# A gated attention layer on 8 cores: layer 1's weights loaded ahead of x, the first coupling periods written out, the gate of the last two chunks placed among the exps, and five V projections moved into the attention

**Trace summary.** How to read it: one execution, slowest core, us unless ns; L and a number is a source line. 1 busy time by engine, 2 the same in 40 slices (tenths; PEclk the granted TensorE clock), 3 DMA queues, 4 the chain that set the end, 5 groups by cost and what they waited for, 6 DMA issues and landing times.

```text
span 1532.9 us, 49645 instructions; the slowest of 8 cores (1528.3 to 1532.9 us)
## 1 busy us (share of the span) xinstructions
PE 1378.9 (90%) x18394; PEld 940.1 (61%) x18394; DVE 791.6 (52%) x1863; ACT 1332.8 (87%) x2009; POOL 49.9 (3%) x104
## 2 busy tenths in 40 slices
PE   1696799999999995999999999999999999999997
PEld 1585688888888863555755444565554444655554
DVE  2774687887878893222222333333333434434666
ACT  1355698988988874999999999999999999999998
POOL 2331000000000000000000000000000000000000
PEclk9998899999999997999999999999999999999999
DMA  8851013122121116311112112113321212222333
GB/s 177 226 163 42 26 57 111 56 73 94 57 103 65 56 56 152 91 33 33 34 47 57 43 44 64 44 43 64 78 61 54 64 53 57 71 64 73 111 106 113
DMA packets 122391, 115.58 MB, mean 75 GB/s; under 512 B 8368, under 2 KB 106928, under 8 KB 121776
## 3 DMA queue, kind: packets, MB, share of 16 engines
q1 hardware_dynamic: 118848, 101.26, 21.2%
q0 software_dynamic: 3312, 11.14, 4.6%
HBM read 89.96 MB, written 33.55 MB: 81 GB/s over the span
## 4 chain that ended last, share of the span: by engine, by line
PE 77%; DVE 7%; issue 5%; DMA 4%; ACT 4%; DVEq 2%; POOL 0%; SPq 0%; ACTq 0%; POOLq 0%
PE PS L747 20%; PE PS L765 18%; PE PS L513 14%; PE PS L529 11%; PE PS L613 9%; ACT PB L877 3%; DMA XT<-x 3%; PE PS L608 3%; PE PS L541 3%; DVE ACC L1375 3%; DMA XF<-x 1%; DVE SST L1393 1%; PE PS L483 1%; DVE QT L1229 0%; PE PS L554 0%
## 5 line engine op out<-in xcount | busy, mean ns | idle before, releaser
L877 ACT ACTIVATE PB<-PS 128x1024 bf16<-128x1024 f32 (+2 forms) x1088 | 906.8, 1037 | 9.6 <-PE PS L747 8.3
L747 PE MATMUL PS<-QT,KT 64*128 64x256 bf16 x3888 | 373.3, 273 | 39.4 <-ACT PB L877 21.3
L765 PEld LDWEIGHTS PS<-VB,PB 128*128 128x128 bf16 x7776 | 274.8, 97 | 167.6 <-issue 165.9
L765 PE MATMUL PS<-VB,PB 128*128 128x66 bf16 x7776 | 344.7, 194 | 24.8 <-DVE ACC L1375 23.4
L747 PEld LDWEIGHTS PS<-QT,KT 64*128 64x128 bf16 x3888 | 147.1, 94 | 265.8 <-issue 239.7
L513 PE MATMUL PS<-XB,W 128*128 128x256 bf16 x1536 | 207.8, 276 | 0.0
L529 PE MATMUL PS<-H,W 128*128 128x256 bf16 x1536 | 181.9, 276 | 10.4 <-ACT H L802 9.6
L1375 DVE COPY ACC<-PS 128x264 f32<-128x264 f32 x128 | 55.4, 432 | 228.6 <-PE PS L765 228.3
L529 PEld LDWEIGHTS PS<-H,W 128*128 128x128 bf16 x1536 | 150.1, 99 | 32.8 <-issue 14.6
L613 PE MATMUL PS<-XB,WQ 128*128 128x512 bf16 x512 | 154.4, 385 | 10.7 <-DVE VB L1225 7.8
L513 PEld LDWEIGHTS PS<-XB,W 128*128 128x128 bf16 x1536 | 150.2, 99 | 18.5
(11 more groups left out here) (98 smaller groups left out, 1177.6 us busy)
## 6 DMA issues: line engine op xcount, KB each, us to landing
XT<-x SPq DMA_DIRECT2D x32, 512.0 KB, 5.4
XF<-x SPq DMA_DIRECT2D x32, 512.0 KB, 5.5
g_s<-TY SPq DMA_DIRECT2D x32, 512.0 KB, 3.0
GS<-g_s SPq DMA_DIRECT2D x128, 128.0 KB, 2.5
XS<-x SPq DMA_DIRECT2D x128, 128.0 KB, 2.4
out<-SST SPq DMA_DIRECT2D x128, 128.0 KB, 1.8
WKV<-wkv POOLq DMA_DIRECT2D x8, 512.0 KB, 7.6
W<-w POOLq DMA_DIRECT2D x1, 2048.0 KB, 17.9
```

The lines of the kernel that those rows point to most:

```text
L747: x = TE.matmul(BANK[2 * (g % 3) + b % 2][:, (b // 2) * 256:(b // 2 + 1) * 256], KT[i][hh * 64:(hh + 1) * 64, (nt - KT0[i]) * 128:(nt - KT ...
L765: x = TE.matmul(BANK[6][:, (2 * hh + j) * VW:(2 * hh + j + 1) * VW], PB[g % NPB][:, col_of(b) + j * 128:col_of(b) + (j + 1) * 128], vbv[i] ...
L877: x = SE.activation(out=dst[:, k, t], in_=src[:, k, t], func=AF.Exp, bias=-MARGIN, scale=1.0 / 32.0)
```

**Starting point.**

| | us |
|---|---|
| median of 3 runs (1542.3 to 1544.22) | 1543.62 |
| the profiled execution's own time | 1534.47 |
| its span on the slowest core | 1532.9 |
| TensorE busy in the span | 1378.9 (90%) |
| ScalarE busy | 1332.8 (87%) |
| VectorE busy | 791.6 (52%) |
| GpSimd busy | 49.9 (3%) |

**Task.**

```python
def _L0_attn_ref(x, W_kqv):                    # 16 heads of 64, S = 4096, D = 1024
    kqv = x @ W_kqv.T
    k_, q_, v_ = jnp.split(kqv, 3, axis=-1)
    ...
    bias = alibi_slopes(H)[:, None, None] * rel.astype(jnp.float32)
    score = jnp.einsum('bhsd,bhnd->bhsn', q, k) / scale + bias[None]
    attn = jax.nn.softmax(score, axis=-1)
    out = jnp.einsum('bhsn,bhnd->bhsd', attn, v)
    ...
def _L0_ffn_ref(x, ...):                       # cn: 1024-1024-512-256-1, gc: 1024-512-256-1
    gf = _global_net(x.mean(axis=1, keepdims=True), ...)
    out = x
    for _ in range(3):
        tf = _coupling_net(out, ...)           # gelu layers, sigmoid at the end
        combined = 0.7 * gf + 0.3 * tf
        coupling = 0.1 + adaptive_range * (combined - 0.5) * 2.0
        out = out + coupling * _twist(out)
    return out

xn = _layernorm(x)
x = x + _L0_attn_ref(xn, W_kqv) * _silu(_L0_ffn_ref(xn, ...))
```

**Patch.**

- W1 is loaded in two parts by GpSimd at the start; x tiles from the fourth on wait for the first part. W2 to W4 are issued after the second pair of tiles' statistics, the global net's weights after the seventh pair's.
- `SPREAD` begins two tiles earlier, with one item behind each tile to the last.
- Periods 1 to 4 are written out, with layer 1 of chunk 3 among the first operations and another order of the same items.
- Between the stages stand 12 projections (8 K, 1 Q, 3 V). The other five V units of the first pair are planned into the first job of the attention, each due before the product that reads it.
- The gate of chunk 14 has its scaling at the exps of groups 8 and 9 and its tanh at those of 14 and 15; that of chunk 15 at 28, 29, 36 and 37. VectorE's parts are at groups 10, 16, 30 and 39 of its list. SyncE's loads of XF and stores of g are moved to fit.

```diff
--- before.py
+++ after.py
@@ -33,6 +33,7 @@
 PAIRS = [5, 7, 2, 6, 3, 1, 4, 0]
 STAGES = [((0, 0),), ((1, 0), (2, 0)), ((3, 0), (4, 0), (5, 4)), ((6, 0), (5, -12), (7, 0))]
 
+NV0 = 3
 BEFORE = {6: 0, 5: 1, 7: 1}
 NXT, NXN, NMV = 6, 8, 4
 NPB, NST, NACC = 4, 4, 4
@@ -40,6 +41,7 @@
 NEARLY = 3
 TZ = TE_ + 2
 E_LAST = NE - 1
+GATE_AT = (10, 16, 30, 39)
 
 
 
@@ -70,13 +72,15 @@
                 self.last[(i, c)] = len(self.groups) - 1
         self.jno = {x: n for n, x in enumerate(self.jobs)}
 
-        first, later = self.pair_units(0), []
-        self.n_early = len(first) - (NC - 1)
-        later += first[self.n_early:]
+
+        units = self.pair_units(0)
+        first = [u for u in units if u[0] == "K"] + [("Q", 0, 0)] + [u for u in units if u[0] == "V"][:NV0]
+        later = [u for u in units if u not in first]
+        self.n_early = len(first)
         for i in range(1, NP):
             later += self.pair_units(i)
         later.sort(key=lambda u: (self.window(u)[1], u[1], "KVQ".index(u[0]), u[2]))
-        self.units = first[:self.n_early] + later
+        self.units = first + later
         self.uidx = {u: r for r, u in enumerate(self.units)}
         self.pe, self.dve = [], []
         self.build()
@@ -91,6 +95,10 @@
 
         kind, i, c = u
         lo = (self.last[(BEFORE[i], NQ - 1)] + 2) // 2 + 1 if i in BEFORE else 0
+        if kind == "V" and i == 0:
+            g = min(g for g in range(self.first[(0, 0)], self.last[(0, 0)] + 1)
+                    if any(nt // 4 == c for _, nt, _ in self.groups[g][2]))
+            return 0, (g + 3) // 2 + 1
         return lo, self.first[(i, 2 * c if kind == "Q" else 0)] // 2 - 1
 
     def build(self):
@@ -130,7 +138,11 @@
 
 
         free, made, taken = 0.0, 0, 0
+        gates = [(through[g], 14, ("G", k)) for k, g in enumerate(GATE_AT)]
         for when, cost, op in urgent:
+            while gates and gates[0][0] < when:
+                free = max(free, gates[0][0]) + gates[0][1]
+                self.dve.append(gates.pop(0)[2])
             while made < taken and (when - free >= 8 or op == ("O", made + NACC)):
                 self.dve.append(("N", made))
                 made += 1
@@ -261,7 +273,8 @@
 
     sConst = sem("sConst")
     sX = [sem(f"sX{i}") for i in range(NXT)]
-    sW1, sWF, sGW, sWT = sem("sW1"), sem("sWF"), sem("sGW"), sem("sWT")
+    sW1 = [sem(f"sW1{i}") for i in range(2)]
+    sWF, sGW, sWT = sem("sWF"), sem("sGW"), sem("sWT")
     sWKV = [sem(f"sWKV{i}") for i in range(NKV)]
     sWQ = [sem(f"sWQ{i}") for i in range(NWQ)]
     gInit = sem("gInit")
@@ -305,19 +318,11 @@
 
     E11, E12, E13, E14, E15 = range(NE - 5, NE)
     P_ORD = [(e, 1) for e in range(NEARLY)]
-    Z_ORD = []
-    for p in range(1, NE - 1):
-        if p - 3 >= 0:
-            P_ORD.append((p - 3, 3))
-        if p - 2 >= 0:
-            P_ORD.append((p - 2, 2))
-        if p >= NEARLY:
-            P_ORD.append((p, 1))
-        Z_ORD.append((p - 1, 1))
-        if p - 3 >= 0:
-            Z_ORD.append((p - 3, 3))
-        if p - 2 >= 0:
-            Z_ORD.append((p - 2, 2))
+    P_ORD += [(0, 2), (1, 2), (0, 3), (3, 1), (1, 3), (2, 2), (4, 1)]
+    Z_ORD = [(0, 1), (1, 1), (0, 2), (2, 1), (1, 2), (0, 3), (3, 1), (1, 3), (2, 2)]
+    for p in range(5, NE - 1):
+        P_ORD += [(p - 3, 3), (p - 2, 2), (p, 1)]
+        Z_ORD += [(p - 1, 1), (p - 3, 3), (p - 2, 2)]
     P_ORD += [(E12, 3), (E13, 2), (E15, 1), (E14, 2), (E13, 3), (E15, 2), (E14, 3), (E15, 3)]
     Z_ORD += [(E14, 1), (E12, 3), (E13, 2), (E15, 1), (E14, 2), (E13, 3), (E15, 2), (E14, 3), (E15, 3)]
     P_NO = {k: i for i, k in enumerate(P_ORD)}
@@ -338,7 +343,8 @@
             items.insert(3, ("l3", e - 1))
         EARLY += items
     EARLY += [("l2", NEARLY - 1), ("l3", NEARLY - 1)]
-    SPREAD = [EARLY[k - 4:k - 3] if 4 <= k < NT - 1 else EARLY[NT - 5:] if k == NT - 1 else [] for k in range(NT)]
+    SPREAD = [EARLY[k - 2:k - 1] if k >= 2 else [] for k in range(NT)]
+    assert sum(SPREAD, []) == EARLY
 
     def col_of(b):
 
@@ -352,6 +358,9 @@
         SY.dma_start(out=identb[:], in_=identb_h[:]).then_inc(sConst, 16)
         SY.dma_start(out=biases[:], in_=bias_h[:]).then_inc(sConst, 16)
         for t in range(NT):
+            if t == 3:
+
+                SY.wait_ge(sW1[0], 16)
             if t >= NXT:
                 SY.wait_ge(vNorm, t - NXT + 1)
             SY.dma_start(out=XT[t % NXT][:], in_=x_h[t * 128:(t + 1) * 128, :]).then_inc(sX[t % NXT], 16)
@@ -362,16 +371,23 @@
 
         SY.wait_ge(aT, NT)
         SY.wait_ge(tG, NC)
-        for e in range(NE):
+        def load_x(e):
             for k in range(2):
                 t = 2 * e + k
                 if e >= 1:
                     SY.wait_ge(vGate, t - 1)
                 SY.dma_start(out=XF[k][:], in_=x_h[t * 128:(t + 1) * 128, :]).then_inc(sXF[k], 16)
+
+        def store_g(e):
             for k in range(2):
                 t = 2 * e + k
                 SY.wait_ge(vGate, t + 1)
                 SY.dma_start(out=g_s[t * 128:(t + 1) * 128, :], in_=TY[k][:]).then_inc(sGst[k], 16)
+
+        for e in range(NE - 2):
+            load_x(e)
+            store_g(e)
+        load_x(NE - 2)
 
         SY.wait_ge(tZ, 3 * NE)
         SY.wait_ge(aH1[1], NF * NE)
@@ -392,9 +408,13 @@
 
         for n in range(NST):
             load(n)
+        store_g(NE - 2)
+        load_x(NE - 1)
         for n in range(NP * NQ):
             SY.wait_ge(vF, n + 1)
             SY.dma_start(out=rows(out_h, n), in_=slot(SST, n)).then_inc(sSO[n % NST], 16)
+            if n == 1:
+                store_g(NE - 1)
             if n + NST < NP * NQ:
                 load(n + NST)
         for k in range(NST):
@@ -408,14 +428,8 @@
         GP.memset(minus_half[:], -0.5)
         GP.drain()
         GP.memset(warm[:], 0.0).then_inc(gInit, 1)
-        GP.wait_ge(sX[3], 16)
-        GP.dma_start(out=W1[:], in_=w1_h[:]).then_inc(sW1, 16)
-        GP.dma_start(out=W2[:], in_=w2_h[:]).then_inc(sWF, 16)
-        GP.dma_start(out=W3[:], in_=w3_h[:]).then_inc(sWF, 16)
-        GP.dma_start(out=W4[:], in_=w4_h[:]).then_inc(sWF, 16)
-        GP.dma_start(out=GW1[:], in_=gw1_h[:]).then_inc(sGW, 16)
-        GP.dma_start(out=GW2[:], in_=gw2_h[:]).then_inc(sGW, 16)
-        GP.dma_start(out=GW3[:], in_=gw3_h[:]).then_inc(sGW, 16)
+        GP.dma_start(out=W1[:, 0:6 * D], in_=w1_h[:, 0:6 * D]).then_inc(sW1[0], 16)
+        GP.dma_start(out=W1[:, 6 * D:], in_=w1_h[:, 6 * D:]).then_inc(sW1[1], 16)
         for s in range(NT // 2):
 
             GP.wait_ge(vStat, s + 1)
@@ -428,6 +442,14 @@
             GP.wait_ge(gRstd, s + 1)
             GP.wait_ge(gMean, s + 1)
             GP.tensor_tensor(out=m, in0=m, in1=r, op=AOP.mult).then_inc(gNmr, 1)
+            if s == 1:
+                GP.dma_start(out=W2[:], in_=w2_h[:]).then_inc(sWF, 16)
+                GP.dma_start(out=W3[:], in_=w3_h[:]).then_inc(sWF, 16)
+                GP.dma_start(out=W4[:], in_=w4_h[:]).then_inc(sWF, 16)
+            if s == 6:
+                GP.dma_start(out=GW1[:], in_=gw1_h[:]).then_inc(sGW, 16)
+                GP.dma_start(out=GW2[:], in_=gw2_h[:]).then_inc(sGW, 16)
+                GP.dma_start(out=GW3[:], in_=gw3_h[:]).then_inc(sGW, 16)
         GP.wait_ge(tGF, 3)
         GP.dma_start(out=WKV[0][:], in_=wkv_h[PAIRS[0]]).then_inc(sWKV[0], 16)
         GP.dma_start(out=WQ[0][:], in_=wq_h[PAIRS[0]]).then_inc(sWQ[0], 16)
@@ -623,7 +645,8 @@
             if item[0] == "uv":
                 _, e, v, i = item
                 if (e, v, i) == (0, 0, 0):
-                    TE.wait_ge(sW1, 16)
+                    for k in range(2):
+                        TE.wait_ge(sW1[k], 16)
                 if (e, v, i) == (0, 1, 0):
                     TE.wait_ge(vNeg, 1)
                 if v == 0 and i == 0:
@@ -649,7 +672,46 @@
         TE.wait_ge(aT, NT)
 
 
-        for p in range(1, NE - 1):
+        layer4(0, 1)
+        uv_unit(3, 0, 0)
+        layer4(1, 1)
+        uv_unit(3, 0, 1)
+        uv_unit(3, 0, 2)
+        layer2(0, 2)
+        layer3(0, 2)
+        layer4(0, 2)
+        layer4(2, 1)
+        layer2(1, 2)
+        layer3(1, 2)
...
+        uv_unit(4, 1, 2)
+        uv_unit(4, 1, 3)
+        layer3(4, 1)
+        for p in range(5, NE - 1):
             A, F, B, C, _ = runs(p)
             if A is not None:
                 uv_unit(A, 0, 0)
@@ -728,11 +790,6 @@
         project(10)
         layer4(E15, 3)
         project(11)
-        project(12)
-        project(13)
-        project(14)
-        project(15)
-        project(16)
 
 
         for op in P.pe:
@@ -740,7 +797,7 @@
                 g = op[1]
                 i, c, blocks = G[g]
                 if P.first[(i, c)] == g:
-                    TE.wait_ge(vU, P.uidx[("Q", i, c // 2)] + 1)
+                    TE.wait_ge(vU, max(P.uidx[("Q", i, c // 2)] + 1, P.n_early))
                 if g >= 3:
                     TE.wait_ge(aE, g - 2)
                 for hh, nt, b in blocks:
@@ -758,6 +815,9 @@
```

(217 more changed lines are left out.)

**Forecast.** Three places where neither TensorE nor ScalarE is full, between full stages, so nearly every idle microsecond filled comes off the end. Gains of 16, 10 and 7 sum to 33, less 3: 1543.6 - 30 = 1513.6, say 1514 us, range 1502 to 1529.

**Effect.** Change in run time: -1.8%.

| | before | after |
|---|---|---|
| median | 1543.92 us (4 runs: 1542.3 to 1544.29) | 1516.69 us (4 runs: 1513.93, 1515.8, 1517.59 and 1536.88) |
| ratio | 1 | 0.982, 95% interval 0.980 to 0.9839 |
| the profiled execution's own time | 1534.47 us | 1515.8 us |
| measured again later (the last experiment below) | 1538.42 us | 1506.43 us; ratio 0.9791, 0.977 to 0.9812 |

What follows compares the result with a forecast made beforehand.

Steps and rivals of the forecast that it cites:

- The transition: Between coupling net and attention: gate among exps, V units among first groups; first job ends near 602, not 623; gain 16.
- the 3 us set aside: Taken off the summed gain of 33 us for V evictions and late XF in the exps.
- The first periods: First coupling periods, 38.0 us with TensorE 22.6 busy: layer 1 of chunk 3 fills the holes; gain 10.
- The start: First stage: later global net weights let x come earlier, two items less stand behind the last tile; gain 7.
- The other side: Chunk 14's XF late, VectorE's list blocked, first jobs stalled, held-back x tiles costing the start: about 1548; slower 0.03.

Runs made afterwards that it cites:

- the last experiment below: The changed kernel itself, nothing undone, measured again with the same runs of the kernel before: 1506.43 us, ratio 0.9791 (0.977 to 0.9812).

**Why the prediction was right.**

The main cause of the gain is that TensorE and ScalarE no longer stand still between the coupling net and the attention, where ScalarE had waited 11.8 us for an x tile of the gate with all exps behind it in its list: 15.0 of the 28.8 us that cores 0 to 3 won from profile to profile. The first coupling periods gave 7.5 and the first stage 6.5. The prediction had 13, 10 and 7, in sum 30 us and 1514; measured 1516.69 (ratio 0.982), and 1506.43 (0.979) in a later measurement; its range of 1502 to 1529 holds both.

1. **The transition** (forecast: exps begin 2 to 3 us after the last layer 4, the first job costs 7 us more for its V units, 5 go to chunk 15's gate, and 3 to V evictions and late x tiles; in all 13). Right in mechanism, 2 us too careful. The exps begin 4.4 us after the last layer 4, the 14th starts at 21.1 instead of 42.9, 21.8 earlier where the forecast had 21 (it put the end of the job at 623 us in the kernel before, where the 14th exp ends at 621.5 on that core), and 6.8 (forecast 5) are given back by the 56th, where the scalings and tanhs of chunk 15's gate now take turns with exps. Most of the 3 us set aside was not needed: in two profiles of the changed kernel no core's ScalarE waited more than 0.8 us for an x tile of the gate. What V evictions cost was not measured by itself.

2. **Which part of the transition does it.** The prediction worked out both parts together and said nothing of either alone. From the last layer 4 to the 56th exp, measured with each part alone:

| us | V units before the exps | five V units in the attention |
|---|---|---|
| gate before the exps | 79.1 (kernel before) | 86.8 |
| gate among the exps | 71.1 | 64.1 (the change) |

The gate among the exps wins 8.0 us with V where it was, and V in the attention wins another 7.0 behind it. V in the attention alone loses 7.7. (In that run VectorE's share of chunk 15's gate stood behind V evictions and ScalarE waited 4.72 us for it, so the 7.7 belong to that order of VectorE's list too.) While the exps are held up behind the gate, which waits 13.2 us for its x tile, TensorE is idle anyway and V units done there are free; put behind the wait they come on top, three of them at a clock that had fallen meanwhile (2.99 to 3.61 us each instead of 1.96). Once the exps run, the same units cost little: with all V ahead of the exps these start 9.2 us later, and the first 14 of them then take 14.2 us from the first start to the last instead of 16.7. Those 2.5 us are what the units cost inside the first job, in which ScalarE waits for scores that stand behind them in TensorE's list; 7.0 of the 9.2 us are left at the 56th exp.

3. **The first periods** (forecast 10, measured 7.5): this term was mis-sized. The direction and the cause were right: with the loop put back the kernel took 8 us longer (10 when each is set against the kernel before on its own chip), and TensorE's layer 2 waited 9.6 us for layer 1's gelus instead of 0.7. But of the 15.4 idle us in the 38 behind the global net, 8.9 are still there (29.1 busy), in waits from layer to layer and for the global net; the forecast filled too many of them. The granted clock of the stretch rose from 0.73 to 0.91; its share in the 7.5 us was not separated from that of the waits.

4. **The start** (forecast 7, measured 6.5): the size was right and half the reason was wrong. The prediction said that putting off the global net's weights lets x come earlier. It does not: the last tile is normalised at 124.8 us instead of 125.5, and with all loads back in their old order the kernel took 1506.55 us against 1506.43. The gain is the other half of the reason, two items less behind the last tile: with the items put back and the new loads kept, the first stage ended 5.7 us later and the kernel took 6.5 us longer (8 in the same way). So of the change's parts in its first stage the list of items counts, and the order of the loads has no measurable effect; the split of W1 was not undone by itself. What sets the pace of x through the first stage, with the last normalisation at 124 to 126 us on cores 0 to 3 of every kernel, was not isolated.

5. **The other side** (forecast: x tile late, VectorE's list blocked, about 1548) did not come: the first x tile of chunk 14's gate landed before its turn at the ninth exp. With the gate before the exps the same tile was waited for 13.2 us, so the distance of eight exps is what removes that wait. It is only just enough: in two profiles of the changed kernel the tile took 12.7 to 16.1 us to land and was there 0.1 to 3.1 us ahead of its scaling, and the longest wait for either tile of the chunk was 0.8 us. The blocked list that the forecast feared is real in small: with chunk 15's gate early and V in the attention, ScalarE waited 4.72 us for additions that stood behind a V eviction on VectorE.

The Trainium skill, page "PSUM — Partial Sum Buffer", section "Engine vs sequencer instructions", says that the queues of ScalarE, VectorE and GpSimd are strictly first in, first out and that matmuls keep program order. The traces agree: in the run with the gate before the exps no exp passed the scaling that waited 13.22 us, and TensorE's V units did not pass the score that waited 17.80 us.

**What to carry to other kernels.**

An operation that waits for a load holds back all that stands behind it in its engine's list; put it as many independent operations later as the load takes, and only then move filler work of another engine into the stretch, because before that the filler was free where it was. Two moves that meet at one wait must be judged together: here they were worth +7.7, -8.0 and -15.0 us, not a sum. And when a stage ends at its last tile, count what stands behind that tile in the longest list before reordering loads: two items were worth 5.7 us, the loads nothing.

**What the runs showed of the hardware that was not expected.**

In the first profile of the changed kernel cores 4 to 7 had 10 to 14 short stretches each between 180 and 562 us, of 4 to 6 us, in which the granted clock stood at a third value beside 1.2 and 2.4 GHz. TensorE was busy without a break in the 10 us before them and in them (in the last one of cores 4 and 5 for 97 and 94%). Two neighbouring windows of core 4:

```profile
180.70:185.90 5.20, 5.20 (x42) 4.30 (x41) 4.17 (x6) 4.68 (x12) 0.00 (x0) 0.81 0.00 2
185.90:196.80 10.90, 10.90 (x105) 9.77 (x104) 5.94 (x7) 8.96 (x21) 0.00 (x0) 1.00 0.39 107
```

The fourteen stretches of core 4 last 68 us together; times 0.19 that is about 13 us, against the 12.2 us by which its span exceeds the mean of cores 0 to 3. Cores 0 to 3 of that profile and all cores of the other seven profiles, one of them of the same kernel, have none.

The stretches keep step with the kernel. On core 4 there is one in each of the loop's periods from chunk 5 to chunk 15, and each begins 8.7 to 10.4 us after the first U copy of its chunk: at 225.8, 254.0 and 283.3 us, with the copies at 216.4, 245.0 and 273.5. That points to the work of a period as what sets them off on that die; it was not isolated, and on every other die in the traces the same work left the clock at 1.00.

The Trainium skill, page "TensorE: Matmul & The Clock Gate", section "Part 1: The HAM clock gate", names such a state, 13/16 of the clock as a limit on peak current of a whole die when three or more of its cores run dense matmuls, held while the load lasts, and has one plan with 1.95 GHz for dense work on all cores. The value and that it takes one die agree with the trace (0.81 on cores 4 to 7 alone). That it is held does not: eight cores ran the coupling net back to back, and in seven of the eight profiles the granted clock from 215 to 555 us was 1.00 on every core; in the eighth the low stretches ended after 4 to 6 us with TensorE still busy.
